# Sort stage of a graph kernel: 16-bit payload, one-hots and slots, with columns innermost

### What is the reference?

```python
def reference(x, src, dst, edge_type_64, ...):
    h = relu(layernorm(x))
    x = x + gat(h, src, dst, ...)       # softmax over the edges of each dst
    h = relu(layernorm(x))
    x = x + relation_hops(h, edge_index=stack([src, dst]), edge_type_64, ...)
    return x                            # 3 hops: softmax over the edges of each src (head)
```

### What was edited?

The payload halves are written as 16-bit integers into memory that is read as 16-bit floats (bit patterns), block one-hots, slot one-hots, slots and products become 16 bits wide, and the layout of each becomes block (or slot) outer and column innermost. Matmuls of the sort thereby read and write with steps: `gather_runs` reads its weights and its moving operand with a step of 13 elements, `rank` reads and writes runs of up to 7. The maximum reads PSUM with a step. ScalarE's share goes to VectorE, and one small operation turns the slot into 16 bits. The code table `number` (0 to 63, each repeated 13 times) takes the place of a broadcast.

```diff
-        payload = arena[:, 5 * COLS:7 * COLS].rearrange("p (c j) -> p c j", j=2)
+        payload = column(5, BF16, odd=None).rearrange("p (j c) -> p j c", j=2)
+        payload_bits = column(5, U16, odd=None).rearrange("p (j c) -> p j c", j=2)
+        number = column(6, BF16)[:, 0:CAP * SC].rearrange("p (n c) -> p n c", c=SC)
...
-        slot_hot = work[:, 2 * SC * NB:2 * SC * NB + 2 * SC * CAP].rearrange("p (a c n) -> p a c n", a=2, c=SC)
+        slot_hot = work[:, 2 * SC * NB:2 * SC * NB + SC * CAP].bitcast(BF16).rearrange("p (a n c) -> p a n c", a=2, c=SC)
...
-        carried = agg_flat[:, 0:4 * SC * NB].rearrange("p (a c j n) -> p a c j n", a=2, c=SC, j=2)
+        slot16 = sb("slot16", [P, SC], BF16)
+        carried = agg_flat[:, 0:2 * SC * NB].bitcast(BF16).rearrange("p (a j n c) -> p a j n c", a=2, j=2, c=SC)
...
-                    to = bank[2 * h + half][:, 0:(hi - lo) * NB].rearrange("p (c n) -> p c n", n=NB)
-                    mm(to, mark16[:], block_hot[:, h, lo:hi, :], True, False)
+                    to = bank[2 * h + half][:, 0:(hi - lo) * NB].rearrange("p (n c) -> p n c", n=NB)
+                    mm(to, mark16[:], block_hot[:, h, :, lo:hi], True, False)
...
-                            last = mm(to[:, at - lo:hi - lo, :], ones16[:], couple[:, h, m:m + 1, :].to_broadcast([P, hi - at, NB]),
+                            last = mm(to[:, :, at - lo:hi - lo], ones16[:], couple[:, h, :, m:m + 1].to_broadcast([P, NB, hi - at]),
                                       False, 2 * m + 4 > hi - 1)
...
-                    last = mm(bank[4 + h][0:CAP, 0:2 * NB], slot_hot[:, h, c, :], carried[:, h, c, :, :].rearrange("p j n -> p (j n)"), c == 0, c == SC - 1)
+                    last = mm(bank[4 + h][0:CAP, 0:2 * NB].rearrange("p (j n) -> p j n", j=2), slot_hot[:, h, :, c], carried[:, h, :, :, c], c == 0, c == SC - 1)
...
-                if n + 2 < CHUNKS:
-                    carry_share(n + 2)
...
-                V.tensor_tensor(block_hot[:, h, :, :], iota16[:, 0:NB].rearrange("p (o n) -> p o n", o=1).to_broadcast([P, SC, NB]),
-                                src_block[:, c].rearrange("p (c o) -> p c o", o=1).to_broadcast([P, SC, NB]), ALU.is_equal).then_inc(hot_made, 1)
+                V.tensor_tensor(block_hot[:, h, :, :], number[:, 0:NB, :],
+                                src_block[:, c].rearrange("p (o c) -> p o c", o=1).to_broadcast([P, NB, SC]), ALU.is_equal).then_inc(hot_made, 1)
...
-                V.tensor_tensor(couple[:, h, :, :], block_hot[:, h, 0:SC - 1:2, :], block_hot[:, h, 1:SC:2, :], ALU.add).then_inc(couples_made, 1)
+                V.tensor_tensor(couple[:, h, :, :], block_hot[:, h, :, 0:SC - 1:2], block_hot[:, h, :, 1:SC:2], ALU.add).then_inc(couples_made, 1)
...
-                V.tensor_tensor(carried[:, h, SHARE:, :, :],
-                                block_hot[:, h, SHARE:, :].rearrange("p c (o n) -> p c o n", o=1).to_broadcast([P, SC - SHARE, 2, NB]),
-                                payload[:, n * SC + SHARE:(n + 1) * SC, :].rearrange("p c (j o) -> p c j o", o=1).to_broadcast([P, SC - SHARE, 2, NB]), ALU.mult)
+                V.tensor_tensor(carried[:, h, :, :, :],
+                                block_hot[:, h, :, :].rearrange("p (o n) c -> p o n c", o=1).to_broadcast([P, 2, NB, SC]),
+                                payload[:, :, n * SC:(n + 1) * SC].rearrange("p j (o c) -> p j o c", o=1).to_broadcast([P, 2, NB, SC]), ALU.mult)
...
-                    slot_at = step(V.reduce_max(slot[:, lo:hi], bank[2 * h + half][:, 0:(hi - lo) * NB].rearrange("p (c n) -> p c n", n=NB), axis=AX))
+                    slot_at = step(V.reduce_max(slot[:, lo:hi], bank[2 * h + half][:, 0:(hi - lo) * NB].rearrange("p (n c) -> p c n", n=NB), axis=AX))
...
+                dve.wait_ge(sort_step, slot_at)
+                slot_at = step(V.tensor_scalar(slot16[:], slot[:], -MARK, None, ALU.add))
...
-                V.tensor_tensor(slot_hot[:, h, :, :], marked_iota[:].rearrange("p (o n) -> p o n", o=1).to_broadcast([P, SC, CAP]),
-                                slot[:].rearrange("p (c o) -> p c o", o=1).to_broadcast([P, SC, CAP]), ALU.is_equal).then_inc(slots_made, 1)
+                V.tensor_tensor(slot_hot[:, h, :, :], number,
+                                slot16[:].rearrange("p (o c) -> p o c", o=1).to_broadcast([P, CAP, SC]), ALU.is_equal).then_inc(slots_made, 1)
```

More of the change, by code:

```diff
@@ L38 @@
 MARK = 4096.0
-SHARE = 3
 TURN_AT = P
-VALID = 1 << 13
+VALID = 1 << 14
 TILES = NG * G // P
@@ L75 @@
 KEEP, RESET, FORGET, TARGET = range(MW)
-assert SC % 2 == 1 and HALF % 2 == 1 and SC * P < MARK and 2 * SC * PAIRS == COLS and SORTED < 1 << 24 and P * COLS == WINDOWS * G and N < MASK and RELS <= 64 and E * 64 + NB < 1 << 24
+assert SC % 2 == 1 and HALF % 2 == 1 and SC * P < MARK and 2 * SC * PAIRS == COLS and SORTED < 1 << 24 and P * COLS == WINDOWS * G and N < MASK and MASK < VALID and RELS <= 64 and SC * P <= MARK and E * 64 + NB < 1 << 24
 ALU = mybir.AluOpType
@@ L214, in gnn_kernel @@
         lane_rows = [sb(f"lane_rows{i}", [P, NB]) for i in range(3)]
-        iota16 = sb("iota16", [P, CAP], BF16)
         ones16 = sb("ones16", [P, P], BF16)
@@ L234, in column @@
             a = arena[:, i * cols:(i + 1) * cols]
-            return (a if dt is F32 else a.bitcast(dt))[0:n, odd * cols:(odd + 1) * cols]
+            a = a if dt is F32 else a.bitcast(dt)
+            return a[0:n, :] if odd is None else a[0:n, odd * cols:(odd + 1) * cols]
         metas = (tmp_meta, arena[:, 0:NG * MW])
@@ L244, in gnn_kernel @@
         work = arena[:, 8 * COLS:10 * COLS]
-        block_hot = work[:, 0:SC * NB].bitcast(BF16).rearrange("p (a c n) -> p a c n", a=2, c=SC)
+        block_hot = work[:, 0:SC * NB].bitcast(BF16).rearrange("p (a n c) -> p a n c", a=2, c=SC)
         ranked_flat = work[:, SC * NB:2 * SC * NB]
-        couple = ranked_flat[:, 0:COUPLES * NB].bitcast(BF16).rearrange("p (a c n) -> p a c n", a=2, c=COUPLES)
+        couple = ranked_flat[:, 0:COUPLES * NB].bitcast(BF16).rearrange("p (a n c) -> p a n c", a=2, c=COUPLES)
         mark16 = sb("mark16", [P, P], BF16)
-        marked_iota = sb("marked_iota", [P, CAP])
-        slot_hot = work[:, 2 * SC * NB:2 * SC * NB + 2 * SC * CAP].rearrange("p (a c n) -> p a c n", a=2, c=SC)
+        slot_hot = work[:, 2 * SC * NB:2 * SC * NB + SC * CAP].bitcast(BF16).rearrange("p (a n c) -> p a n c", a=2, c=SC)
         slot = sb("slot", [P, SC])
-        carried = agg_flat[:, 0:4 * SC * NB].rearrange("p (a c j n) -> p a c j n", a=2, c=SC, j=2)
+        slot16 = sb("slot16", [P, SC], BF16)
+        carried = agg_flat[:, 0:2 * SC * NB].bitcast(BF16).rearrange("p (a j n c) -> p a j n c", a=2, j=2, c=SC)
         summed = agg_flat[0:CAP, 4 * SC * NB + 4 * CAP:4 * SC * NB + 4 * CAP + 4 * NB].rearrange("p (a j n) -> p a j n", a=2, j=2)
-        nought = sb("nought", [P, 1])
         runs = agg_flat[0:NB, 4 * SC * NB:4 * SC * NB + 4 * CAP].rearrange("p (a n) -> p a n", a=4).bitcast(I32)
@@ L334, in gnn_kernel @@
         run_turned = sem("run_turned")
-        share_carried = sem("share_carried")
         run_sized = sem("run_sized")
@@ L706, in _ @@
                 both = other_f.bitcast(U16).rearrange("p (c j) -> p c j", j=2)
-                do(T.tensor_copy(both, payload))
+                do(T.tensor_copy(both.rearrange("p c j -> p j c"), payload_bits))
                 scatter_all(1, lambda c: other_f.bitcast(I32)[:, c:c + 1], 16 * SC * PAIRS)
@@ L790, in rank @@
                 for half, (lo, hi) in enumerate(((0, HALF), (HALF, SC))):
-                    to = bank[2 * h + half][:, 0:(hi - lo) * NB].rearrange("p (c n) -> p c n", n=NB)
-                    mm(to, mark16[:], block_hot[:, h, lo:hi, :], True, False)
+                    to = bank[2 * h + half][:, 0:(hi - lo) * NB].rearrange("p (n c) -> p n c", n=NB)
+                    mm(to, mark16[:], block_hot[:, h, :, lo:hi], True, False)
                     n_odd = (hi // 2) - (lo // 2)
                     first = 1 - lo % 2
-                    mm(to[:, first:first + 2 * n_odd - 1:2, :], ones16[:], block_hot[:, h, lo - 1 + first:lo - 1 + first + 2 * n_odd - 1:2, :], False, False)
+                    mm(to[:, :, first:first + 2 * n_odd - 1:2], ones16[:], block_hot[:, h, :, lo - 1 + first:lo - 1 + first + 2 * n_odd - 1:2], False, False)
                     if half == 0:
@@ L806, in rank @@
                 for m in range(COUPLES):
-                    mm(bank[6][0:NB, 0:1], couple[:, h, m, :], ones16[:, 0:1], m == 0, False)
-                last = mm(bank[6][0:NB, 0:1], block_hot[:, h, SC - 1, :], ones16[:, 0:1], False, True)
+                    mm(bank[6][0:NB, 0:1], couple[:, h, :, m], ones16[:, 0:1], m == 0, False)
+                last = mm(bank[6][0:NB, 0:1], block_hot[:, h, :, SC - 1], ones16[:, 0:1], False, True)
                 last.then_inc(run_sized, 1)
@@ L814, in gather_runs @@
                 pe.wait_ge(slots_made, n + 1)
-                pe.wait_ge(share_carried, n + 1)
                 if n >= 2:
```

(20 more changed lines are left out.)

### Where does the old version spend its time?

How to read it: one execution, slowest core, us unless ns; L and a number is a source line. 1 busy time by engine, 2 the same in 40 slices (tenths; PEclk the granted TensorE clock), 3 DMA queues, 4 the chain that set the end, 5 groups by cost and what they waited for, 6 DMA issues and landing times.

```text
span 9528.0 us, 269696 instructions
## 1 busy us (share of the span) xinstructions
PE 7968.0 (84%) x61105; PEld 6902.6 (72%) x61105; DVE 7743.0 (81%) x33665; ACT 7495.8 (79%) x24462; POOL 6838.5 (72%) x7069
## 2 busy tenths in 40 slices
PE   7967777777777888888887888888887888888887
PEld 6856666666665777777776777777776777777776
DVE  8989999999997777777777777777776777777776
ACT  6749999999987777777777777777776777777776
POOL 2447777777775777777776777777776777777776
PEclk9989999999998999999999999999998999999999
DMA  2014444444444555555555555555555555555555
GB/s 55 5 47 106 110 108 108 108 108 110 107 111 135 158 160 157 161 155 161 156 160 164 158 159 157 161 155 161 157 159 163 159 159 157 161 155 162 157 159 147
DMA packets 1127106, 1308.98 MB, mean 137 GB/s; under 512 B 446660, under 2 KB 840730, under 8 KB 1126716
## 3 DMA queue, kind: packets, MB, share of 16 engines
q1 hardware_dynamic: 896038, 843.26, 28.7%
q0 software_dynamic: 229264, 460.98, 19.1%
q10 hardware_dynamic: 1670, 3.16, 0.1%
HBM read 1041.61 MB, written 261.38 MB: 137 GB/s over the span
## 4 chain that ended last, share of the span: by engine, by line
PE 34%; DMA 22%; issue 16%; DVE 12%; POOL 10%; ACT 4%; SPq 1%; DVEq 1%; POOLq 0%; ACTq 0%
PE bank L782 26%; DMA agg<-agg_d,arena 19%; POOL agg L744 10%; PE bank L959 3%; PE bank L944 3%; PE bank L912 2%; DVE agg L1690 2%; DVE arena L1789 2%; DVE agg L1680 2%; ACT arena L1100 2%; DMA agg<-feat_d,arena 1%; ACT arena L1180 1%; DVE arena L1766 1%; DMA edges_by_source<-agg,run_at 1%; DVE arena L1670 1%
## 5 line engine op out<-in xcount | busy, mean ns | idle before, releaser
L744 POOL DMA_INDIRECT agg<-agg_d,arena x5124 | 4871.4, 951 | 1686.3 <-issue 1371.8
L1789 DVE TENSOR_TENSOR arena<-agg,bank 128x256 f32<-128x256 f32 x2562 | 1078.8, 421 | 1404.4 <-DMA agg<-agg_d,arena 1181.6
L782 PE MATMUL bank<-arena 128*128 128x129 f32 x10248 | 1762.0, 295 | 303.1 <-ACT arena L1180 296.6
L744 POOL DMA_INDIRECT agg<-feat_d,arena x1708 | 1624.3, 951 | 531.0 <-issue 411.7
L782 PEld LDWEIGHTS bank<-arena 128*128 128x128 f32 x10248 | 1378.5, 195 | 430.1 <-issue 405.2
L1176 ACT ACTIVATE arena<-arena 128x1 f32<-128x1 f32 x2562 | 755.3, 295 | 1156.0 <-DVE arena L1654 1125.3
L782 PE MATMUL bank<-tmp,wide 128*128 128x256 f32 x5124 | 1578.4, 391 | 5.2 <-DMA wide<-left_d 5.2
L782 PE MATMUL bank<-tmp,kw_s 128*128 128x256 f32 x5124 | 1568.0, 388 | 0.1
L959 PE MATMUL bank<-ident,arena 128*128 128x128 f32 x5124 | 1029.2, 283 | 512.6 <-DVE arena L1789 510.2
L959 PEld LDWEIGHTS bank<-ident,arena 128*128 128x128 f32 x5124 | 695.3, 144 | 937.9 <-DVE arena L1789 717.1
L1171 ACT ACTIVATE arena<-agg,arena 128x256 f32<-128x256 f32 x2562 | 1341.7, 524 | 18.0 <-DVE arena L1782 12.3
(11 more groups left out here) (250 smaller groups left out, 16244.7 us busy)
## 6 DMA issues: line engine op xcount, KB each, us to landing
state_d<-arena SPq DMA_DIRECT2D x488, 455.0 KB
arena<-key_d SPq DMA_DIRECT2D x489, 448.0 KB
arena<-type_d SPq DMA_DIRECT2D x367, 448.0 KB
wide<-left_d SPq DMA_DIRECT2D x2562, 64.0 KB
agg<-agg_d,arena POOLq DMA_INDIRECT x5124
agg<-feat_d,arena POOLq DMA_INDIRECT x1708
arena<-er_d SPq DMA_DIRECT2D x854, 1.0 KB
arena<-peers SPq DMA_DIRECT2D x489, 7.0 KB
```

The costliest lines, as they stand in the source:

```text
L744: nc.gpsimd.indirect_dma_start(out=rows_r[:, k % R, c, 0:width], out_offset=None, in_=table, in_offset=bass.IndirectOffsetOnAxis(ap=peer_r ...
L782: return nc.tensor.matmul(out, lhsT, rhs, start=start, stop=stop)
L1789: V.tensor_tensor(val_r[:, j % R, :, 0:F], rows_r[:, j % R, :, 0:F], bank[0][:, 0:G].rearrange("p (c f) -> p c f", c=2), ALU.mult).then_in ...
```

### How fast was the old version?

| what | value |
|---|---|
| median time | 9528.93 us |
| profiled execution, its span | 9528.0 us |
| TensorE busy, share of the span | 7968.0 us, 84% |
| VectorE busy | 7743.0 us, 81% |
| ScalarE busy | 7495.8 us, 79% |
| GpSimd busy | 6838.5 us, 72% |
| stores of the sort, first and last start | 75.3 and 615.9 us |

### What was predicted before the run?

The prediction took VectorE to bound the sort, TensorE just behind: 0.67 us less per chunk, 83 us in all, of which some 15 us are taken back, gives 9460 us, from 9410 to 9535 in 8 cases of 10.

### Faster or slower?

New time over old: 1.0224, so slower.

The changed kernel takes 9740.24 us, the median of four runs (9738.9 to 9748.71), beside 9530.49 us of the kernel before (9524.03 to 9532.22): a ratio of 1.0224, with a 95% interval from 1.0212 to 1.0236. That is 210 us longer.

A forecast was written before the change was run, and what follows sets the result against it.

The forecast's parts named there:

- VectorE's operations would get 0.67 us shorter per chunk: In the sort: VectorE's shorter and longer operations net 0.67 us less per chunk, 83 us in all.
- the block one-hot: VectorE in the sort, 637 elements: falls from 809 ns to about 0.52 us per chunk (-0.29).
- the slot one-hot: VectorE in the sort, 832 elements: falls from 1.01 to 0.63 us per chunk (-0.38).
- the product: VectorE in the sort, now all 1274 elements: falls from 1165 ns to 0.89 us per chunk (-0.28).
- the sum of couples: VectorE in the sort: couples read with step 2, from 318 ns to about 0.45 us per chunk (+0.13).
- the slot's conversion: VectorE in the sort: the added operation on the slot costs 0.15 us more per chunk.
- 83, less 15: Sort total: 83 us saved on VectorE, some 15 us taken back by TensorE's other matmuls and the stores.
- the price of the gather: TensorE in the sort: 13 one-pass products with stepped reads cost perhaps half the 26 passes' 2.4 us per chunk.
- The story told for the other side: TensorE in the sort: rank matmuls double to 3.7 us, gather 1.2, bound 4.9 us a chunk, 9590 us; slower: chance 0.15.
- the stores: In the sort: stores in series, issue 1.8 us, landing after 3.1, near the pace at about 3.7 us per chunk.

### Why was the prediction wrong?

The main cause: the 13 matmuls of the gather (`gather_runs`, slot one-hots times products, once per chunk of 13 columns) now read their moving operand, 98 columns of 16 bits, with a step of 13 elements (26 bytes). That takes 2.0 ns per column, 2.56 us a chunk, at either level of TensorE's clock. With nothing altered but the gather's reads, made contiguous over the same buffers (so that the slices hold mixed columns), the gather took 0.75 us, a chunk 3.80 us in place of 6.10, and the kernel 9474.23 us in place of 9740.24. Of the two operands it is the moving one that sets the time: stepped alone it made the gather 2.51 us, the weights stepped alone 1.68.

- That VectorE's operations would get 0.67 us shorter per chunk was right, almost to the row (0.655 measured): the block one-hot was forecast at 0.52 us and took 0.508, the slot one-hot 0.63 and 0.626, the product 0.89 and 0.875, the sum of couples 0.45 and 0.466, the slot's conversion 0.15 and 0.172. With the gather's reads contiguous, a chunk took 3.80 us beside 4.40 before, and the sort's last store started 77 us sooner than before; the prediction had 83, less 15. The Trainium skill, VectorE: DVE Perf Modes (Mode 2×_1P), says that two results per cycle want 16-bit operands with step 1 and that a step of 2 loses it; the rows agree (318 ns became 466 where the couples' reads went to step 2).
- The step that failed is the price of the gather: "13 one-pass products, with stepped reads, perhaps half" of 2.4 us. It measured 2.56, and so TensorE, busy 100%, set the pace, and not VectorE, whose busy share fell from 99% to 57%. No row that the prediction drew on had a matmul that reads with such a step, and half the passes was taken for half the time. The Trainium skill, SBUF — State Buffer (Door 1: The DMA port swizzle), states that memory lines are 16 bytes and that each access to a new line pays a penalty, so that a step of up to 8 elements of 16 bits is free. By that rule a step of 26 bytes would have lost on each column; the runs agree, at 2.0 ns per column in both operands. For a shorter step they do not: the 7 weight loads with which TensorE counts the edges of each block, six of them now with a step of 6 elements, took 0.58 us together where they had taken 0.26, both at a clock of 1.00, and there the measurement decides.
- The clock was left out of the prediction. It fell from 1.00 to 0.63 in the stretch of 200 to 300 us while TensorE showed 100% busy: the profile's busy time counts the gather's 2.56 us in full, though the same number of columns takes 0.75 us when read contiguously. It stayed at 0.53 to 0.60 with the matmuls of the rank (13 a chunk, which count the earlier edges of the same block) made contiguous, and was at 1.00 and 0.91 with the gather's. So the gather's stepped reads bring the clock down; by what means is not shown. At 0.50 the rank took 2.85 us, not 1.87. The Trainium skill, TensorE: Matmul & The Clock Gate (What's actually happening), has the clock gate at two levels, 1.2 and 2.4 GHz. The trace agrees: 24 of the 25 half-microsecond stretches from 248.0 to 260.5 us show 0.50 and the last, in which the clock rose, 0.76, while 66 to 68 us shows 1.00; a mean between the two levels is a mixture.
- How the 1.70 us a chunk divides is an estimate: in the run with the gather's reads contiguous, a chunk took 3.40 us on TensorE at full clock (from 301.59 to 304.99 us); 1.81 more of gather makes 5.2, which is 0.8 over the old 4.40, some 100 us in all. The other 0.9 us, some 110 us in all, is put down to the clock: at 0.50 the rank was 0.98 us longer and the turn of the gathered result 0.14 (0.45, not 0.31). Against the kernel before, at full clock, the gather itself grew by only 0.15 us (2.41 to 2.56), the rank by 0.38 (1.30 to 1.68, without waits) and the count of each block's edges by 0.33 (0.34 to 0.67), in sum 0.86, near those 0.8. So the gather's part in the loss is that it did not get shorter, and that it brought the clock down.
- The story told for the other side had the right end and the wrong means. TensorE did become the bound, but the prediction let the rank's stepped reads and writes double its matmuls to 3.7 us, with 1.2 us of gather, for 9590 us. The rank's own steps were worth 48 us of the sort and 34 us of the total (9706.16 us with rank reads and writes contiguous and the gather still stepped). The gather and the clock did the rest.
- The prediction also put the stores, each issued after the one before has landed, near the pace at 3.7 us a chunk. With the gather's reads contiguous an issue took 1.24 us in the median, not 1.82, and a chunk 3.80; 33 of the 124 stores then waited last for the landing of the one before, so whether the stores would bind a still shorter chunk is open.

### What carries over to other kernels?

A layout that suits one engine has to be priced on each engine that reads it: here 0.67 us won on VectorE stood against a gather 1.8 us longer on TensorE than with contiguous reads, and by the estimate above (5.2 us a chunk, where it had been 4.40) a full clock would not have paid it back. A matmul whose time is the same at both levels of the clock, as the gather's 2.56 us was, is not bound by the array; here it was bound by its reads, and a TensorE shown as 100% busy was in part waiting. Where passes are to be halved, ask for a row of the same access pattern before halving the price.

### What did the runs show of the hardware?

- VectorE's writes with a long step are far dearer than its reads with one. Where VectorE kept the old order at 16 bits, 832 elements written 64 apart took 3.88 us and 637 written 49 apart 3.10 us, over 4.5 ns per element; the same operations with contiguous elements took 0.626 and 0.508 us. A product of 1274 elements that read one operand with a step of 49 took 2.79 us, 2.2 ns per element; with contiguous elements it took 0.875 us.
- The maximum that reads PSUM with a step cost next to nothing: 516 ns for 343 values, 505 before.
- Stepped weights cost like a stepped moving operand, 2.0 ns per column, but are hidden behind it: the gather took 1.68 us with the weights stepped alone, 2.51 with the moving operand alone, 2.56 with both.
- GpSimd's issue of an indirect store took 0.95 us in the median beside a VectorE that was busy 57%. Where VectorE's product took 6.25 us (written 98 elements apart), one issue inside it took 4.50 us and ended 0.3 us after that product did; the mean of 35 was 4.1 us. What holds it up is not shown.
